# One core of attention: the second copy of q moves to ScalarE, the copy of k moves behind a subtraction, and a head's third step takes the order of its other steps

## The chip, the cores and the metric

The kernel runs on one core of a Trainium2 chip. Five engines work side by side, each through its own instructions in order: TensorE (PE: matrix products into PSUM, with its weight loads PEld), VectorE (DVE), ScalarE (ACT), GpSimd (POOL) and SyncE (SP), which here issues all transfers. They meet at semaphores that the kernel sets and waits for by hand. The metric is the device time of one execution in microseconds (us); lower is better.

## The reference

The input x is (8, 768, 32, 32) in fp32: 8 images, 768 channels, 1024 positions. It is normalised in 32 groups, goes through attention with 12 heads of 64 channels over the 1024 positions, through an output projection, and is added to x:

```python
qkv = xs @ in_proj_w.T + in_proj_b          # xs: group-normed x, (8, 1024, 768)
scores = jnp.einsum('bhqd,bhkd->bhqk', q, k) / jnp.sqrt(jnp.float32(D_HEAD))
attn = jax.nn.softmax(scores, axis=-1)
out = jnp.einsum('bhqk,bhkd->bhqd', attn, v)
out = out @ out_proj_w.T + out_proj_b
x = x + out
```

## The kernel before, in words

**Pairs, heads and steps.** Two heads of an image make a pair; there are 8 x 6 = 48 pairs, numbered 0 to 47, and 96 heads. A head has eight steps (`t` = 0 to 7, `KT` = 8), one for each block of 128 keys; a pair has 16 (`g` = 0 to 15). All engines loop over the same 768 steps `s`. The first head of a pair (g = 0 to 7) is called the even head here, the second (g = 8 to 15) the odd one. The third step of a head is t = 2, which is g = 2 or g = 10.

**One step.** TensorE makes 128 x 1024 scores into `ps_s` (L1008 and L1010, four matmuls). ScalarE takes the exponent into `work` (L659) and rounds it to `ph` (L663). VectorE adds it to the running sum of the head, `sums` (L826). GpSimd subtracts the rounded value from the exact one into `pl` (L559). Two steps later TensorE multiplies v by `ph` (L959) and by `pl` (L962) into `ps_o`: the function `values`, four matmuls. Every operand is split into a rounded high and a low part in this way, as the products are made in fp32r.

**Between them.** Each step also carries half of a projection chain (`run_chain`, L899 or L917: 9 matmuls into `ps_c`) for the next pair's q, k or v, or for the output of the image before. Steps t = 2 to 6 also make the eight products of which the next head's row maxima are taken: one product (L929, two matmuls into `ps_m`) and one maximum of it on VectorE (L750, `nmx`). There is one `ps_m`, so each product waits for the maximum before it.

**A q and k chain.** When one is done (at even g: 0, 2, 8, 10), ScalarE writes the high parts `ka` and `qa` from PSUM (L604, twice), VectorE the low parts (L723 `ka`, L714 `qb`), and GpSimd copies q's high part to the other 64 partitions (L524, semaphore `q_dup`) and k's to `kb` (L526, `k_dup`). The first of the eight products of a head waits for `q_dup`, for VectorE's low part of k, and for `inv_row` (L815) of the head before, which reads `ps_m`.

**A head's end.** Of the last head `ps_o` is read out in step t = 1: ScalarE copies half of it (L670) behind that step's exponent and rounding, then VectorE adds the other half (L837, semaphore `o_added`). The `values` of the new head's first block, which stand in step t = 2, overwrite `ps_o` and wait for `o_added`.

**Other work.** In pairs 1 to 4 of images 0 to 6 VectorE takes statistics of the next image at g = 0, 1 and 5 (L687). In an image's last pair ScalarE and VectorE normalise the next image at g = 0 to 7. In the first image there is no output chain, so its third step at g = 10 carries none.

**What sets the order.** It is written out by hand, by each engine's loop over the steps; there is no scheduler. On TensorE the third step stands apart: scores, the whole half chain, the first product for the maxima, then `values`. All other steps have scores, product, `values`, a third of the half chain, a second product, the rest.

Of the kernel before, what the change touches and what calls it, by code (L numbers as in the profile page):

```python
# [8 lines left out]
ACT = mybir.ActivationFunctionType  # L9
AX_X = mybir.AxisListType.X  # L10

P = 128
HALF = 512
D = 64
# [5 lines left out]
def conv_attention_kernel(nc, x, w_all, b_qkv, b_out, group_mean, out):  # L20
# [4 lines left out]
    NH = S // HALF  # L25
# [5 lines left out]
    LAG = 2  # L31
# [19 lines left out]
    def half_of(i):  # L51
        return slice(i * HALF, (i + 1) * HALF)


    slots = {}
    chains = [("qk", 0, 0, 0), ("qk", 0, 0, 1), ("v", 0, 0, 0), ("v", 0, 0, 1), ("qk", 0, 1, 0)]
# [20 lines left out]
    nth = {}  # L77
# [41 lines left out]
    with ExitStack() as ctx:  # L119
# [125 lines left out]
        def wait(eng, s, value):  # L245
            if value > 0:
                eng.wait_ge(s, value)
# [250 lines left out]
        @block.gpsimd  # L498
        def _(pool):
            def rstd(b):  # L500
                pool.wait_ge(gn_step, b * 4 + 4)
                nc.gpsimd.tensor_tensor(g_rstd[:], g_var[:], minus_half[:], ALU.pow).then_inc(gn_rstd, 1)

            nc.gpsimd.memset(ident[:], 0.0).then_inc(consts_set, 1)
            pool.wait_ge(consts_set, 1)
            nc.gpsimd.affine_select(out=ident[:], in_=ident[:], compare_op=ALU.not_equal, fill=1.0, base=0,
                                    pattern=[[-1, P]], channel_multiplier=1).then_inc(consts_set, 1)
            pool.wait_ge(consts_set, 2)
            nc.gpsimd.memset(minus_half[:], -0.5).then_inc(consts_set, 1)
            pool.wait_ge(consts_set, 3)  # L510
            nc.gpsimd.memset(kb[D:D + 1, :, :].bitcast(F32), 1.0).then_inc(consts_set, 1)
            pool.wait_ge(consts_set, 4)
            rstd(0)
            pool.wait_ge(gn_rstd, 1)
            pool.wait_ge(consts_in, CONSTS)

            q_bias = ball[0:D, :].rearrange("p (k u) -> p k u", u=3)[:, :, 0:2]
            nc.gpsimd.tensor_scalar(q_bias, q_bias, SCALE, None, ALU.mult).then_inc(consts_set, 1)

            def duplicate(c):  # L520

                name, n, h, i = c
                pool.wait_ge(qk_hi, 2 * nth[c])
                nc.gpsimd.tensor_copy(qa[D:P, h, half_of(i)], qa[0:D, h, half_of(i)]).then_inc(q_dup, 1)  # L524
                pool.wait_ge(q_dup, nth[c])
                nc.gpsimd.tensor_copy(kb[0:D, h, half_of(i)], ka[D:P, h, half_of(i)]).then_inc(k_dup, 1)  # L526
                pool.wait_ge(k_dup, nth[c])

            def normalise(n, i):

                pool.wait_ge(rcp_in, 32 * (n + 1))
                pool.wait_ge(o_added, 2 * (n + 1))
                nc.gpsimd.tensor_tensor(o_n[:, i, :], o_n[:, i, :], rcp[:, i, :], ALU.mult).then_inc(o_norm, 1)

            def o_low(n, i, high, low):
                pool.wait_ge(o_hi, NH * n + i + 1)
                nc.gpsimd.tensor_tensor(low, o_n[:, i, :], high.bitcast(F32), ALU.subtract).then_inc(o_lo, 1)

            for c in chains[0:2]:
                duplicate(c)  # L540

            for s in range(TILES):
                n, g = divmod(s, STEPS)
                b, pair = divmod(n, PAIRS)
                if g % 2 == 0:
                    c = slots[n][g // 2 - 1] if g else slots[n - 1][7] if n else chains[4]
                    if c and c[0] == "qk":
                        wait(pool, p_lo, s)
                        wait(pool, o_norm, NH * (n if g >= 8 else n - 1))
                        wait(pool, o_lo, NH * (n - 1) + (2 if g > 8 else 1 if g > 6 else 0))  # L550
                        duplicate(c)
                if n and g in (6, 8):
                    o_low(n - 1, g // 8, oh[:], ol[:])
                if n and g in (4, 5):
                    normalise(n - 1, g - 4)
                pool.wait_ge(p_hi, s + 1)
                pool.wait_ge(p_sum, added(s))
                wait(pool, pv, s - 1)
                nc.gpsimd.tensor_tensor(pl[:, s % 2, :], p_f[:, s % 2, :], ph[:, s % PH, :].bitcast(F32), ALU.subtract).then_inc(p_lo, 1)  # L559
                if b + 1 < B and pair == PARTS and g == 10:  # L560
                    rstd(b + 1)
                    pool.wait_ge(gn_rstd, b + 2)
            for i in range(NH):
                normalise(N - 1, i)
            for i in range(NH):
                o_low(N - 1, i, tail_last[0][:, i, :], tail_last[1][:, i, :])

        @block.scalar
        def _(act):
# [27 lines left out]
            def read_chain(c):  # L597
                name, n, h, i = c
                if name == "qk":
                    act.wait_ge(chain_done, number[c] + 1)  # L600
                    bank = ps_c[bank_of[c]]
                    col = 3 * (n % PAIRS) + h
                    for rows, dst in ((slice(D, P), ka), (slice(0, D), qa)):
                        nc.scalar.activation(dst[rows, h, half_of(i)], bank[rows, :], ACT.Identity,  # L604
                                             bias=ball[rows, col:col + 1]).then_inc(qk_hi, 1)
                elif name == "v":
                    act.wait_ge(chain_done, number[c] + 1)
                    if i == 0:
                        wait(act, v_turned, NH * n)
                    bank = ps_c[bank_of[c]]  # L610
                    col = 3 * (n % PAIRS) + 2
                    nc.scalar.activation(v_t[:, half_of(i)], bank[:], ACT.Identity, bias=ball[:, col:col + 1]).then_inc(v_read, 1)
# [72 lines left out]
        def _(dve):  # L685
# [62 lines left out]
            def maximum(hd, m, bank):  # L748
                dve.wait_ge(max_ready, KT * hd + m + 1)
                nc.vector.tensor_reduce(nmx[:, hd % 2, m:m + 1], bank[:], AX_X, ALU.max, negate=True).then_inc(max_done, 1)  # L750
# [34 lines left out]
            for s in range(TILES + 3):  # L785
# [28 lines left out]
                    wait(dve, inv_out, 16 * (hd - 1))  # L814
                    nc.vector.tensor_copy(inv_row[:], ps_m[0:KT, 0:P]).then_inc(inv_copied, 1)  # L815
                maxes = MAXES.get(t, ()) if hd + 1 < HEADS else ()
                if t != 2:
                    for m in maxes:
                        maximum(hd + 1, m, ps_m)
                if s < TILES and t:  # L820
                    dve.wait_ge(p_exp, s + 1)
                    if t == 1:
# [1 line left out]
                    else:  # L824
                        dve.wait_ge(p_sum, added(s) - 1)
                    nc.vector.tensor_tensor(sums[:], p_f[:, (s - 1) % 2, :] if t == 1 else sums[:], p_f[:, s % 2, :],  # L826
                                            ALU.add).then_inc(p_sum, 1)
                if t == 2:
                    for m in maxes:
                        maximum(hd + 1, m, ps_m)  # L830
                if c and c[0] == "qk":
                    read_q(c)
                first = D * ((hd - 1) % 2)
# [24 lines left out]
        def _(pe):  # L858
# [73 lines left out]
            def next_max(hd, m):  # L932
                if m == 0:
                    wait(pe, inv_copied, hd - 1)
                pe.wait_ge(max_done, KT * hd + m)
                max_tile(hd, m, ps_m)
# [14 lines left out]
            def values(u):  # L951
                n, h, t = u // STEPS, u // KT % 2, u % KT
                pe.wait_ge(p_hi, u + 1)
                if t == 0:
                    wait(pe, o_added, u // KT)
                    if h == 0:
                        pe.wait_ge(v_lo, NH * (n + 1))
                for i in range(NH):
                    nc.tensor.matmul(ps_o[:, half_of(i)], v[:, n % 2, t, h, :], ph[:, u % PH, half_of(i)], start=(t == 0), stop=False)  # L959
                pe.wait_ge(p_lo, u + 1)  # L960
                for i in range(NH):
                    last = nc.tensor.matmul(ps_o[:, half_of(i)], v[:, n % 2, t, h, :], pl[:, u % 2, half_of(i)], start=False,  # L962
                                            stop=(t == KT - 1))
                last.then_inc(pv, 1)
# [27 lines left out]
            for s in range(TILES + 2):  # L992
# [20 lines left out]
                if t == 2:  # L1013
                    if b + 1 < B and pair == PARTS and g == 10:
                        pe.wait_ge(gn_step, 4 * b + 8)
                    if c:
                        run_chain(c, js)
                    if maxes:
                        next_max(hd + 1, maxes[0])
                    values(s - LAG)  # L1020
                else:
                    if maxes:
                        next_max(hd + 1, maxes[0])
                    if s >= LAG:
                        values(s - LAG)
                    if c:
                        run_chain(c, js[0:1])
                    if len(maxes) > 1:
                        next_max(hd + 1, maxes[1])
                    if c:  # L1030
                        run_chain(c, js[1:])
                if hd and t == 0:

                    pe.wait_ge(p_sum, (KT - 1) * hd)
# [71 lines left out]
```

## Time and profile before

| | us |
|---|---|
| median of 3 runs (lowest to highest) | 3789.54 (3788.96 to 3789.54) |
| the profiled execution | 3788.58 |
| its span | 3786.8 |
| PE busy | 3605.5 (95%) |
| DVE busy | 2829.3 (75%) |
| POOL busy | 2458.0 (65%) |
| ACT busy | 2238.9 (59%) |

The span runs from the first to the last instruction; the execution's own time is 1.78 us longer. The granted clock of TensorE is 0.99 of full speed over the span. PE's busy time counts matmuls, whose ends are modelled, so it is read here by starts: two matmuls that follow one another start 0.23 us apart.

### The profile page before, as it was taken

The page shows a single profiled execution, that of the slowest core. Times are in us where ns is not written, and L with a number is a line of the kernel's source. Part 1 is how long each engine was busy: PE and PEld are TensorE (multiplying, and loading weights), DVE is VectorE, ACT ScalarE, POOL GpSimd, SP SyncE. Part 2 cuts the span into 40 slices and gives each one's busy share as a digit, 9 for nine tenths or more (in the row PEclk, how much of TensorE's full clock was granted, in tenths as well). Part 3 has the DMA queues.
Part 4 walks back from the last instruction along what each step waited for, and adds up shares of the span by engine and source line. Part 5 has one row for each costly group of instructions (what it writes and reads, how often), then busy time and mean ns, then how long its engine had stood idle before and what let it go on. Part 6 is the DMA issues. An engine that isn't in the chain of part 4 may idle for free.

```text
span 3786.8 us, 45153 instructions
## 1 busy us (share of the span) xinstructions
PE 3605.5 (95%) x15968; PEld 2862.4 (76%) x15968; DVE 2829.3 (75%) x2719; ACT 2238.9 (59%) x2434; POOL 2458.0 (65%) x1361
## 2 busy tenths in 40 slices
PE   6888889999999999999999999999999999999998
PEld 5666667777777777778777777877777877787876
DVE  6778877777777787777877777777777777777772
ACT  4555565556665666565655566656565656665652
POOL 2665666666776667666666676667666766676763
PEclk9999999999999999999999999999999999999999
DMA  3222233333332333233332433333333333322343
GB/s 101 91 83 88 84 116 110 103 131 117 112 111 103 130 115 123 101 127 102 126 114 90 139 115 122 98 106 135 115 113 103 106 126 111 126 95 84 120 150 125
DMA packets 184575, 423.25 MB, mean 112 GB/s; under 512 B 21920, under 2 KB 32800, under 8 KB 184352
## 3 DMA queue, kind: packets, MB, share of 16 engines
q1 hardware_dynamic: 184352, 420.37, 32.7%
q8 instruction: 128, 2.10, 0.2%
q14 instruction: 95, 0.78, 0.1%
HBM read 326.18 MB, written 93.72 MB: 111 GB/s over the span
## 4 chain that ended last, share of the span: by engine, by line
PE 74%; DVE 12%; ACT 6%; issue 4%; POOL 4%; DMA 1%; SPq 0%; POOLq 0%; DVEq 0%; ACTq 0%
PE ps_c L899 23%; PE ps_m L929 10%; PE ps_s L1010 8%; PE ps_s L1008 8%; PE ps_o L959 7%; PE ps_o L962 7%; PE ps_c L917 6%; DVE sums L826 4%; ACT work L659 3%; DVE nmx L750 2%; POOL pl L559 2%; PE ps_m L1039 2%; ACT work L670 1%; ACT ph L663 1%; DVE xl L707 1%
## 5 line engine op out<-in xcount | busy, mean ns | idle before, releaser
L559 POOL TENSOR_TENSOR pl<-work,ph 128x1024 fp32r<-128x1024 f32 x768 | 1879.1, 2447 | 1182.4 <-DVE sums L826 926.4
L659 ACT ACTIVATE work<-ps_s 128x1024 f32<-128x1024 f32 x768 | 785.3, 1023 | 1068.4 <-PE ps_s L1010 1065.1
L750 DVE TENSOR_REDUCE nmx<-ps_m 128x1 f32<-128x1024 f32 x764 | 932.5, 1221 | 360.6 <-PE ps_m L929 360.3
L826 DVE TENSOR_TENSOR sums<-sums,work 128x1024 f32<-128x1024 f32 x576 | 885.9, 1538 | 108.5 <-ACT work L659 105.6
L663 ACT ACTIVATE ph<-work 128x1024 fp32r<-128x1024 f32 x768 | 815.4, 1062 | 24.4
L929 PE MATMUL ps_m<-ka,qa 128*128 128x512 f32 x1528 | 504.7, 411 | 114.0 <-DVE nmx L750 60.9
L1008 PE MATMUL ps_s<-qa,ka 128*128 128x512 f32 x1536 | 513.2, 415 | 19.6 <-DMA qb<-max_row 18.4
L1010 PE MATMUL ps_s<-qb,kb 65*128 65x512 f32 x1536 | 488.9, 400 | 0.0
L959 PE MATMUL ps_o<-ph,v 128*128 128x512 f32 x1536 | 485.2, 397 | 2.3 <-DVE work L837 2.3
L962 PE MATMUL ps_o<-pl,v 128*128 128x512 f32 x1536 | 481.6, 395 | 3.4 <-POOL pl L559 3.4
L899 PE MATMUL ps_c<-xh,wqk_h 128*128 128x512 f32 x1152 | 453.1, 393 | 16.8 <-DVE xl L707 7.7
L929 PEld LDWEIGHTS ps_m<-ka,qa 128*128 128x128 f32 x1528 | 264.1, 190 | 251.4 <-DVE nmx L750 110.2
L899 PE MATMUL ps_c<-xl,wqk_h 128*128 128x512 f32 x1152 | 451.5, 392 | 0.0
L899 PE MATMUL ps_c<-xh,wqk_l 128*128 128x512 f32 x1152 | 451.1, 392 | 0.0
L959 PEld LDWEIGHTS ps_o<-ph,v 128*128 128x128 f32 x1536 | 292.8, 191 | 72.3 <-issue 2.7
L962 PEld LDWEIGHTS ps_o<-pl,v 128*128 128x128 f32 x1536 | 290.7, 189 | 72.2 <-POOL pl L559 5.1
L1010 PEld LDWEIGHTS ps_s<-qb,kb 65*128 65x128 f32 x1536 | 293.9, 191 | 66.4
L1008 PEld LDWEIGHTS ps_s<-qa,ka 128*128 128x128 f32 x1536 | 265.8, 191 | 82.1 <-issue 24.5
L899 PEld LDWEIGHTS ps_c<-xh,wqk_h 128*128 128x128 f32 x1152 | 217.6, 189 | 71.3 <-issue 16.5
L792 DVE TENSOR_REDUCE den<-ps_m 128x8 f32<-128x1024 f32 x96 | 117.5, 1224 | 192.3 <-PE ps_m L1039 192.3
L899 PEld LDWEIGHTS ps_c<-xh,wqk_l 128*128 128x128 f32 x1152 | 217.6, 189 | 46.3
L899 PEld LDWEIGHTS ps_c<-xl,wqk_h 128*128 128x128 f32 x1152 | 217.8, 189 | 45.3
(149 smaller groups left out, 4632.0 us busy)
## 6 DMA issues: line engine op xcount, KB each, us to landing
w_h<-wo_hi_scratch SPq DMA_DIRECT2D x86, 384.0 KB, 4.2
w_l<-wo_lo_scratch SPq DMA_DIRECT2D x86, 384.0 KB, 5.2
wqk_h<-w_hi_scratch SPq DMA_DIRECT2D x84, 384.0 KB, 4.1
wqk_l<-w_lo_scratch SPq DMA_DIRECT2D x84, 384.0 KB, 4.5
work<-inv_scratch SPq DMA_DIRECT2D x96, 256.0 KB, 3.6
o_scratch<-oh SPq DMA_DIRECT2D x94, 256.0 KB, 2.0
o_scratch<-ol SPq DMA_DIRECT2D x94, 256.0 KB, 2.3
work<-x_dram SPq DMA_DIRECT2D x90, 256.0 KB, 3.1
```

Of the source, the lines that this page charges most:

```text
L559: nc.gpsimd.tensor_tensor(pl[:, s % 2, :], p_f[:, s % 2, :], ph[:, s % PH, :].bitcast(F32), ALU.subtract).then_inc(p_lo, 1)
L659: nc.scalar.activation(p_f[:, s % 2, :], ps_s[:], ACT.Exp).then_inc(p_exp, 1)
L663: nc.scalar.activation(ph[:, s % PH, :], p_f[:, s % 2, :], ACT.Copy).then_inc(p_hi, 1)
L750: nc.vector.tensor_reduce(nmx[:, hd % 2, m:m + 1], bank[:], AX_X, ALU.max, negate=True).then_inc(max_done, 1)
L826: nc.vector.tensor_tensor(sums[:], p_f[:, (s - 1) % 2, :] if t == 1 else sums[:], p_f[:, s % 2, :], ALU.add).then_inc(p_sum, 1)
L899: last = nc.tensor.matmul(bank[:], ww[:, j, :], xx[:, j, half_of(i)], start=(j == 0 and k == 0), stop=(j == CT - 1 and k == 2))
L917: last = nc.tensor.matmul(bank[:], ww[:, j, :], oo[:, j, :], start=(j == 0 and k == 0), stop=(j == CT - 1 and k == 2))
L929: last = nc.tensor.matmul(bank[:, half_of(i)], qa[:, h, m * P:(m + 1) * P], ka[:, h, half_of(i)], start=True, stop=True)
L959: nc.tensor.matmul(ps_o[:, half_of(i)], v[:, n % 2, t, h, :], ph[:, u % PH, half_of(i)], start=(t == 0), stop=False)
L962: last = nc.tensor.matmul(ps_o[:, half_of(i)], v[:, n % 2, t, h, :], pl[:, u % 2, half_of(i)], start=False, stop=(t == KT - 1))
L1008: nc.tensor.matmul(ps_s[:, half_of(i)], ka[:, h, rows], qa[:, h, half_of(i)], start=True, stop=False)
L1010: last = nc.tensor.matmul(ps_s[:, half_of(i)], kb[0:D + 1, h, rows], qb[0:D + 1, h, half_of(i)], start=False, stop=True)
```

## The change

Three edits. On GpSimd the copy of q (L524) goes; ScalarE makes it behind its own two reads of the chain, with one instruction more per chain (192 in all). GpSimd's copy of k (L526) is issued behind the step's subtraction (L559) rather than ahead of it. And the third step of a head is given the order of the others, on TensorE (`values` first, then a third of the half chain, the product, the rest) and on VectorE (maximum before the sum).

```diff
@@ GpSimd, duplicate and the loop over the steps
                 pool.wait_ge(qk_hi, 2 * nth[c])
-                nc.gpsimd.tensor_copy(qa[D:P, h, half_of(i)], qa[0:D, h, half_of(i)]).then_inc(q_dup, 1)
-                pool.wait_ge(q_dup, nth[c])
                 nc.gpsimd.tensor_copy(kb[0:D, h, half_of(i)], ka[D:P, h, half_of(i)]).then_inc(k_dup, 1)
...
-                if g % 2 == 0:
-                    c = slots[n][g // 2 - 1] if g else slots[n - 1][7] if n else chains[4]
-                    if c and c[0] == "qk":
-                        wait(pool, p_lo, s)
...
-                        duplicate(c)
...
                 nc.gpsimd.tensor_tensor(pl[:, s % 2, :], p_f[:, s % 2, :], ph[:, s % PH, :].bitcast(F32), ALU.subtract).then_inc(p_lo, 1)
+                if g % 2 == 0:
+                    c = slots[n][g // 2 - 1] if g else slots[n - 1][7] if n else chains[4]
+                    if c and c[0] == "qk":
+                        pool.wait_ge(p_lo, s + 1)
...
+                        duplicate(c)
@@ ScalarE, read_chain
+                    act.wait_ge(qk_hi, 2 * nth[c])
+                    nc.scalar.activation(qa[D:P, h, half_of(i)], qa[0:D, h, half_of(i)], ACT.Copy).then_inc(q_dup, 1)
@@ VectorE
-                if t != 2:
-                    for m in maxes:
-                        maximum(hd + 1, m, ps_m)
+                for m in maxes:
+                    maximum(hd + 1, m, ps_m)
...
-                if t == 2:
-                    for m in maxes:
-                        maximum(hd + 1, m, ps_m)
@@ TensorE
                 if t == 2:
                     if b + 1 < B and pair == PARTS and g == 10:
                         pe.wait_ge(gn_step, 4 * b + 8)
-                    if c:
-                        run_chain(c, js)
-                    if maxes:
-                        next_max(hd + 1, maxes[0])
+                elif maxes:
+                    next_max(hd + 1, maxes[0])
+                if s >= LAG:
                     values(s - LAG)
...
+                if c:
+                    run_chain(c, js[0:1])
+                if t == 2 and maxes:
+                    next_max(hd + 1, maxes[0])
+                if len(maxes) > 1:
+                    next_max(hd + 1, maxes[1])
+                if c:
+                    run_chain(c, js[1:])
```

TensorE, third step of the odd head of pair 20, before. `ps_s` are the scores, `ps_c` the half chain, `ps_m` the product for the maxima, `ps_o` the `values`:

```order
L1008 MATMUL ps_s<-qa,ka 128x512 x2
L1010 MATMUL ps_s<-qb,kb 128x512 x2
L917 MATMUL ps_c<-ohs,w_h 128x512
...
L917 MATMUL ps_c<-ohs,w_l 128x512
L929 MATMUL ps_m<-ka,qa 128x512 x2
L959 MATMUL ps_o<-ph,v 128x512 x2
L962 MATMUL ps_o<-pl,v 128x512 x2
L1008 MATMUL ps_s<-qa,ka 128x512 x2
```

And now (the lines have other numbers):

```order
L1004 MATMUL ps_s<-qa,ka 128x512 x2
L1006 MATMUL ps_s<-qb,kb 128x512 x2
L955 MATMUL ps_o<-ph,v 128x512 x2
L958 MATMUL ps_o<-pl,v 128x512 x2
L913 MATMUL ps_c<-ohs,w_h 128x512
...
L913 MATMUL ps_c<-ohs,w_l 128x512
L925 MATMUL ps_m<-ka,qa 128x512 x2
L913 MATMUL ps_c<-ohs,w_h 128x512
...
L1004 MATMUL ps_s<-qa,ka 128x512 x2
```

`values` moved from the end of the step to directly behind the scores. Nine matmuls stood between the scores and the product, now seven do, and six of the chain stand behind the product.

VectorE at the same place, before. `work<-ps_o,work` is the addition at a head's end, `sums` the running sum, `nmx` a maximum:

```order
L837 TENSOR_TENSOR work<-ps_o,work 64x1024
L723 SCALAR_TENSOR_TENSOR ka<-ps_c,ball,ka 64x512
L815 COPY inv_row<-ps_m 8x128
L826 TENSOR_TENSOR sums<-sums,work 128x1024
L750 TENSOR_REDUCE nmx<-ps_m 128x1
L714 SCALAR_TENSOR_TENSOR qb<-ps_c,ball,qa 64x512
L750 TENSOR_REDUCE nmx<-ps_m 128x1 x2
```

And now:

```order
L833 TENSOR_TENSOR work<-ps_o,work 64x1024
L723 SCALAR_TENSOR_TENSOR ka<-ps_c,ball,ka 64x512
L815 COPY inv_row<-ps_m 8x128
L750 TENSOR_REDUCE nmx<-ps_m 128x1
L825 TENSOR_TENSOR sums<-sums,work 128x1024
L714 SCALAR_TENSOR_TENSOR qb<-ps_c,ball,qa 64x512
L750 TENSOR_REDUCE nmx<-ps_m 128x1 x2
```

The step's maximum moved ahead of its sum; all else stands as it was.

## Rows read from the trace of the kernel before

**Rows 1.** The page, part 1: busy us, share of the span, instructions.

```profile
PE 3605.5 (95%) x15968; PEld 2862.4 (76%) x15968; DVE 2829.3 (75%) x2719; ACT 2238.9 (59%) x2434; POOL 2458.0 (65%) x1361
```

**Rows 2.** PE's waits: line, waited for, total us, times, longest.

```profile
PE ps_m L929 <- POOL qa L524: 37.7, 41, 3.7
...
PE ps_m L929 <- DVE inv_row L815: 15.3, 33, 1.6
...
PE ps_o L959 <- DVE work L837: 2.3, 1, 2.3
```

**Rows 3.** Timeline of pair 24, even head, steps t = 1, 2: start, us, engine, line.

```profile
1924.70 0.63 PE L1010 MATMUL ps_s<-qb,kb 65*128 65x512 f32 x2
...
1925.37 1.03 ACT L659 ACTIVATE work<-ps_s 128x1024 f32<-128x1024 f32 x1 [1.68 <-PE ps_s L1010]
...
1926.43 1.06 ACT L663 ACTIVATE ph<-work 128x1024 fp32r<-128x1024 f32 x1
...
1927.52 1.02 ACT L670 ACTIVATE work<-ps_o 64x1024 f32<-64x1024 f32 x1
...
1928.16 0.71 PE L1008 MATMUL ps_s<-qa,ka 128*128 128x512 f32 x2
...
1928.57 1.23 DVE L837 TENSOR_TENSOR work<-ps_o,work 64x1024 f32<-64x1024 f32 x1 [0.91 <-ACT work L670]
...
1929.18 0.40 PE L899 MATMUL ps_c<-xh,w_h 128*128 128x512 f32 x1
...
1929.27 0.69 ACT L604 ACTIVATE qa<-ps_c,ball 64x512 fp32r<-64x512 f32 x1
...
1931.24 0.62 PE L929 MATMUL ps_m<-ka,qa 128*128 128x512 f32 x2
...
1932.60 0.62 PE L1008 MATMUL ps_s<-qa,ka 128*128 128x512 f32 x2
```

**Rows 4.** Timeline of pair 20, even head (with statistics), third step.

```profile
1620.70 0.71 PE L1008 MATMUL ps_s<-qa,ka 128*128 128x512 f32 x2
...
1623.87 0.28 DVE L815 COPY inv_row<-ps_m 8x128 f32<-8x128 f32 x1
...
1624.20 0.73 PE L929 MATMUL ps_m<-ka,qa 128*128 128x512 f32 x2 [0.26 <-DVE inv_row L815]
...
1625.32 1.22 DVE L750 TENSOR_REDUCE nmx<-ps_m 128x1 f32<-128x1024 f32 x1
...
1625.69 0.62 PE L1008 MATMUL ps_s<-qa,ka 128*128 128x512 f32 x2
...
1626.46 0.73 DVE L714 SCALAR_TENSOR_TENSOR qb<-ps_c,ball,qa 64x512 fp32r<-64x512 f32 x1
```

**Rows 5.** Timeline of pair 20, odd head, third and fourth step.

```profile
1658.32 0.71 PE L1008 MATMUL ps_s<-qa,ka 128*128 128x512 f32 x2
...
1658.73 1.22 DVE L837 TENSOR_TENSOR work<-ps_o,work 64x1024 f32<-64x1024 f32 x1 [0.28 <-ACT work L670]
...
1661.81 0.70 PE L929 MATMUL ps_m<-ka,qa 128*128 128x512 f32 x2 [0.22 <-POOL qa L524]
...
1663.25 0.62 PE L1008 MATMUL ps_s<-qa,ka 128*128 128x512 f32 x2
...
1664.84 1.22 DVE L750 TENSOR_REDUCE nmx<-ps_m 128x1 f32<-128x1024 f32 x1 [0.31 <-PE ps_m L929]
...
1666.26 0.63 PE L929 MATMUL ps_m<-ka,qa 128*128 128x512 f32 x2
```

**Rows 6.** The instructions of L524, GpSimd's copy of q: min/median/max ns.

```profile
L524 POOL CAST qa<-qa x192: 604/607/1691, 28.5 to 3668.7; 64x512 fp32r<-64x512 f32 x192
```

**Rows 7.** Timeline, longest waits of L929: pair 7 odd, pair 23 even and odd.

```profile
675.96 0.69 PE L929 MATMUL ps_m<-ka,qa 128*128 128x512 f32 x2 [1.33 <-POOL qa L524]
...
1849.58 0.70 PE L929 MATMUL ps_m<-ka,qa 128*128 128x512 f32 x2 [1.65 <-POOL qa L524]
...
1894.19 0.70 PE L929 MATMUL ps_m<-ka,qa 128*128 128x512 f32 x2 [1.78 <-POOL qa L524]
```

More of the change, by code:

```diff
@@ L544, in _ @@
                 b, pair = divmod(n, PAIRS)
-                if g % 2 == 0:
-                    c = slots[n][g // 2 - 1] if g else slots[n - 1][7] if n else chains[4]
-                    if c and c[0] == "qk":
-                        wait(pool, p_lo, s)
-                        wait(pool, o_norm, NH * (n if g >= 8 else n - 1))
-                        wait(pool, o_lo, NH * (n - 1) + (2 if g > 8 else 1 if g > 6 else 0))
-                        duplicate(c)
                 if n and g in (6, 8):
@@ L559, in _ @@
                 nc.gpsimd.tensor_tensor(pl[:, s % 2, :], p_f[:, s % 2, :], ph[:, s % PH, :].bitcast(F32), ALU.subtract).then_inc(p_lo, 1)
+                if g % 2 == 0:
+                    c = slots[n][g // 2 - 1] if g else slots[n - 1][7] if n else chains[4]
+                    if c and c[0] == "qk":
+                        pool.wait_ge(p_lo, s + 1)
+                        wait(pool, o_norm, NH * (n if g >= 8 else n - 1))
+                        wait(pool, o_lo, NH * (n - 1) + (2 if g >= 8 else 0))
+                        duplicate(c)
                 if b + 1 < B and pair == PARTS and g == 10:
@@ L1015, in _ @@
                         pe.wait_ge(gn_step, 4 * b + 8)
-                    if c:
-                        run_chain(c, js)
-                    if maxes:
-                        next_max(hd + 1, maxes[0])
+                elif maxes:
+                    next_max(hd + 1, maxes[0])
+                if s >= LAG:
                     values(s - LAG)
[L1021 to L1031, printed above, removed]
+                if c:
[6 more added lines that the diff above has]
+                    run_chain(c, js[1:])
                 if hd and t == 0:
```

## The prediction

> **What bounds the kernel now.** I began with the page's engine shares: TensorE is busy 95% of the span, the next engine 75% [rows 1]. So the end moves only with what TensorE does and waits for, and the change takes no matmul away. Next I read TensorE's list of waits. Its first product of each head (L929) waited 37.7 us in 41 cases for GpSimd's copy of q and 15.3 us in 33 cases for `inv_row` [rows 2]: both lie in the third step, and the change aims at them. The same list holds a line that looks like nothing: `values` (L959) waited for VectorE's addition L837, which sets `o_added`, once, for 2.3 us. I therefore went to the timeline of the third step, to see how much cover that wait has.
>
> In pair 24 the even head's third step starts at 1928.16 and the next at 1932.60: 4.44 us, and nothing is waited for [rows 3]. Give times from the step's start. The scores take 1.02; L837 runs from 0.41 to 1.64; the chain's nine matmuls go from 1.02 to 3.08, then the product, and `values` last. `o_added` comes at 1.64, with more than 1.8 us in hand. That cover is the nine matmuls, and the change takes them from ahead of `values`.
>
> **The new wait.** `values` now stands behind the scores at 1.02, and L837 ends at 1.64. A semaphore takes some 0.06 more: `inv_row` ends at 1624.15 and the product that waits for it starts at 1624.20 [rows 4]. So `values` starts at 1.70: a wait of 0.68. It isn't chance. From the scores of step t = 1, ScalarE's exponent, its rounding, its copy L670 and VectorE's L837 come one behind another: L1010 starts at 1924.70, L837 ends at 1929.80, 5.10 later, while TensorE gets from that L1010 to the place of `values` in 4.48 (1929.18) [rows 3]. Nothing in the change shortens this chain, and each of 95 heads' ends has it; the odd head of pair 20 has the same 0.41 to 1.63 [rows 5].
>
> What stands behind it: `values` 0.92 (four matmuls by 0.23), a third of the half chain 0.69, the product 0.46, the other six 1.38. After a wait TensorE loses a little more: from the late product to the next step are 1.49 in pair 20's even head and 1.44 in its odd one [rows 4, 5], against 1.36 without a wait [rows 3]. I take 0.10; in 88 steps, and a second time in 28, that makes some 12 us of the sum below. The product stands at 1.70 + 0.10 + 0.92 + 0.69 = 3.41, and the step is 3.41 + 0.46 + 1.38 = 5.25 long; I use 5.24.
>
> The Trainium skill ("TensorE: Matmul & The Clock Gate", on the 16 sub-arrays) has TensorE's queue pull weight loads ahead of matmuls in flight, by which a restart might cost nothing. The rows show 0.08 to 0.13; by the rule the sum below would be some 12 us smaller.
>
> **Is the product still late?** At 3.41 it needs three things. ScalarE's reading of q ends at 1929.96, which is 1.80 [rows 3]; the added copy has the same 64 x 512 elements. No row shows it on ScalarE; the ends are GpSimd's 0.61 for the same copy [rows 6] and ScalarE's 0.69 from PSUM [rows 3]. I take 0.69: done at 2.5, and 0.9 of cover. `inv_row` ends at 2.74 without statistics but at 3.45 with them [rows 4], so in those heads the product waits to 3.51 and restarts with another 0.10: step 5.44. The ScalarE instruction itself delays the exponent behind it by at most 0.69, 192 times. In the third step the exponent then ends at 2.49 + 1.03 = 3.52, and TensorE meets it only in the next step's scores, at 5.24; a head's first step has the same instructions ahead of its exponent. So it costs nothing; without this cover the cost would be 192 x 0.69 = 132 us. GpSimd's copy of k is wanted at the next head's first step, at least six steps on: nothing. GpSimd saves 192 copies that hold nobody once q comes from elsewhere. SyncE's queue gets the same waits in the same order, and no transfer is moved.
>
> **The third steps, by kind.** In pair 20's heads they are 4.99 with statistics [rows 4] and 4.93 in the odd head [rows 5]. The latter is 0.49 over 4.44 where the row's idle time is 0.22, so I add 0.27 to an idle time to get a step's loss.
>
> Even heads: 12 (pair 0 of images 1 to 6, all of image 7) go from 4.44 to 5.24, +9.6. The 28 with statistics (four pairs of seven images) go from 4.99 to 5.44, +12.6. The 7 last pairs wait 1.65 for q now [rows 7], which ScalarE brings late (normalisation stands ahead); the copy then comes about as late, but six chain matmuls stand behind the product where `values` stood, two more: +0.3 each, +2.1. Pair 0 has no head to finish and loses its wait: -1.6. Sum +22.7.
>
> Odd heads: 22 ordinary ones go from 4.93 to 5.24, +6.8. In five the copy of q met VectorE's sum and took 1.69 instead of 0.61 [rows 6], and the product waited 1.33 [rows 7], a step of 6.04: -0.8 each, -4.0. Six last pairs wait 1.78 [rows 7], a step of 6.49: -1.25 each, -7.5; the seventh had no wait, +0.8. Two have half the wait, +1.3. Six in pair 4 wait for the group statistics at the place of `o_added`, and get 0. In image 0 (five) there is no chain: the third step gets shorter by 0.9 and VectorE gives it back in the fourth, 0. Pair 47 has no next head, 0. Sum -2.6. So the odd heads pay for themselves, and the even ones pay in full.
>
> **The fourth step.** VectorE now takes the maximum before the sum. The maximum starts 0.67 behind the product, at 4.08; sum and low part of q follow, each starting about 1.14 behind the one before (1625.32 to 1626.46 [rows 4]), then 0.66: VectorE is free at 7.02, which is 1.78 into the fourth step. Today its first maximum starts at 1.59 there (1664.84), and the second product stands at 3.01 (1666.26) [rows 5]. A maximum that starts at 1.78 ends at 3.00, plus 0.06: 0.05 late and 0.10 for the restart. I take 0.15 in the 12, and 0.10 in 28 even and 30 odd heads, whose fourth steps have some of it now: 1.8 + 2.8 + 3.0 = +7.6. The bounds are 0 (VectorE gets there in time) and 0.35 a head (no overlap of its instructions), 0 to +25.
>
> **Sum.** 22.7 - 2.6 + 7.6 = +27.7. The profiled execution took 3788.58, of which 1.78 lie outside the span and stay; 3816.3. The median of the runs is 0.96 above it: 3817 for what is measured. Bounds: without restarts (12 less) and without the fourth step's term, +8; with 0.35 a head there and 0.2 more at `o_added`, about +60, but the rows put the truth near the middle.
>
> **Rivals.** (1) *More than that, 3834.* GpSimd's copy of k now stands behind the subtraction of step t = 0, just where VectorE wants the head's first sum. Where the two meet today one of them takes 1.69 instead of 0.61 [rows 6]. If this delays the sum, L837 comes later and so does `values`. VectorE waits 0.91 for ScalarE ahead of L837 in even heads but 0.28 in odd ones [rows 3, 5]; a copy of 0.61 behind which the sum stands overruns that by 0.33, in 48 heads: +16. It decides from 0.28 on. Against it: the copies that stood ahead of that subtraction are gone, so it starts earlier. The Trainium skill ("SBUF — State Buffer", "Who interferes with whom") says that a VectorE instruction with two SBUF inputs and a GpSimd instruction that reads SBUF exclude one another for a whole instruction. The longest row of the copy agrees.
>
> (2) *No change, 3790 to 3797.* The wait for `o_added` comes, but restarts cost nothing, the fourth step holds, and the last pairs gain 1 us more each from a less loaded GpSimd: 27.7 - 12 - 7.6 - 7 = +1. For it: the large waits that go are real. Against it: each of three terms would have to be at its end.
>
> (3) *Faster, 3743.* One mechanism: `o_added` is there when TensorE comes, because the scores of t = 1 or ScalarE's three instructions run ahead, and every third step takes 4.44. Gain: 28 x 0.55 + 22 x 0.49 + 5 x 1.6 + 6 x 2.05 = 46. It decides where L837 ends before 0.96, 0.68 earlier than now. The large idle times in rows 7 speak for a gain; the same end of L837 in three heads of different pairs speaks against it.
>
> (4) The change doesn't do what it says: with statistics the product hangs on `inv_row`, not on q, so the new copy frees nothing there. That is in the sum.
>
> **How the numbers follow.** The sum as worked out 0.72, with a range of its own of 3803 to 3831; rival 1 0.13; rival 2 0.10; rival 3 0.05. Leaving out rival 3 and the ends of the others, the range is 3799 to 3836. About 0.2% (7.6 us) is what a measurement of this kernel tells from no change: faster 0.05, same 0.09, slower 0.86.
>
> **What would show it.** In the trace after: `values` waiting for L837 (its new line) some 90 times, about 0.6 each, near 60 us in all; the waits for q's copy gone; for `inv_row` left in the heads with statistics; a third step of 5.2 in heads that have 4.44 or 4.93 now; fourth steps near 5.0. If `values` waits less than 20 us in total the forecast is wrong at its root. If it waits 60 but the time is unchanged, restarts and the fourth step are mis-sized.

## The result and the profile after

The changed kernel takes 3827.32 us in the median of four runs (3826.04 to 3828.95) beside 3789.54 (3788.96 to 3790.14) of the kernel before: the ratio is 1.0107, with a 95% interval of 1.0094 to 1.0120. It is slower by 38 us. The forecast was 3817 with a range of 3799 to 3836.

The page of the changed kernel, busy us by engine; it answers to [rows 1]:

```profile
PE 3636.5 (95%) x15968; PEld 2860.0 (75%) x15968; DVE 2820.6 (74%) x2719; ACT 2379.6 (62%) x2626; POOL 2332.6 (61%) x1169
```

As many matmuls and as many instructions on VectorE as before. 140 us more of ScalarE and 125 less of GpSimd are mostly the copy of q, and neither engine bounds the kernel: that the sums look better on GpSimd says nothing of the time.

TensorE's waits in the changed kernel (line, waited for, total us, times, longest); they answer to [rows 2]:

```profile
PE ps_m L925 <- DVE nmx L750: 61.4, 50, 3.7
PE ps_o L955 <- issue: 26.1, 47, 0.6
PE ps_o L955 <- DVE work L833: 26.1, 41, 2.3
...
PE ps_m L925 <- ACT qa L605: 4.9, 4, 1.2
PE ps_m L925 <- DVE inv_row L815: 4.4, 3, 1.9
```

The product's waits for q's copy (37.7 us) and `inv_row` (15.3) have shrunk to 4.9 and 4.4. In their place `values` (L955) waits 26.1 us in 41 cases for the addition L833, and 26.1 us in 47 cases for "issue". Those 47 look like something else and are not: they are the even heads, and in the timeline their `values` starts just behind the end of L833 like the odd heads'. A line "issue" only says that the profile found no releaser. Some 52 us in 88 waits stand where one wait of 2.3 us stood; that one is still among them.

Timeline of pair 24, even head, third and fourth step (start, us, engine, line); the third step answers to [rows 3]:

```profile
1945.51 0.71 PE L1004 MATMUL ps_s<-qa,ka 128*128 128x512 f32 x2
...
1945.92 1.23 DVE L833 TENSOR_TENSOR work<-ps_o,work 64x1024 f32<-64x1024 f32 x1 [0.52 <-ACT work L670]
...
1947.25 0.70 PE L955 MATMUL ps_o<-ph,v 128*128 128x512 f32 x2 [0.56 <-issue]
...
1948.92 0.61 PE L925 MATMUL ps_m<-ka,qa 128*128 128x512 f32 x2
...
1949.57 1.22 DVE L750 TENSOR_REDUCE nmx<-ps_m 128x1 f32<-128x1024 f32 x1 [1.33 <-PE ps_m L925]
...
1950.73 0.62 PE L1004 MATMUL ps_s<-qa,ka 128*128 128x512 f32 x2
...
1950.83 1.22 DVE L825 TENSOR_TENSOR sums<-sums,work 128x1024 f32<-128x1024 f32 x1
...
1951.97 0.73 DVE L714 SCALAR_TENSOR_TENSOR qb<-ps_c,ball,qa 64x512 fp32r<-64x512 f32 x1
...
1952.63 1.20 DVE L750 TENSOR_REDUCE nmx<-ps_m 128x1 f32<-128x1024 f32 x1
...
1953.89 0.73 PE L925 MATMUL ps_m<-ka,qa 128*128 128x512 f32 x2
...
1955.84 0.61 PE L1004 MATMUL ps_s<-qa,ka 128*128 128x512 f32 x2
```

L833 ends at 1947.15, 1.64 into the step, where L837 ended before. `values` starts 0.10 behind it, 0.72 later than its place. The product stands at 3.41 and the step is 5.22 long (4.44 before). In the fourth step VectorE runs maximum, sum, low part of q, maximum in one go from 1949.57; the next product finds that second maximum ended at 1953.83 and starts at 1953.89, 3.16 into the step, where it stood at 2.96 in the same head before and at 3.01 in [rows 5]. That step is 5.11 long (4.79 before).

The odd head of pair 20, which answers to [rows 5]:

```profile
1674.80 0.70 PE L955 MATMUL ps_o<-ph,v 128*128 128x512 f32 x2 [0.60 <-DVE work L833]
...
1676.50 0.62 PE L925 MATMUL ps_m<-ka,qa 128*128 128x512 f32 x2
...
1678.36 0.63 PE L1004 MATMUL ps_s<-qa,ka 128*128 128x512 f32 x2
...
1681.49 0.74 PE L925 MATMUL ps_m<-ka,qa 128*128 128x512 f32 x2
...
1683.45 0.62 PE L1004 MATMUL ps_s<-qa,ka 128*128 128x512 f32 x2
```

Here the profile does name L833 for the same wait (0.60). The third step, which began at 1673.03, is 5.33 long, the fourth 5.09.

By steps, each step's length summed over all pairs from the starts of the scores in the two timelines: the work ahead of the first step +1.5, third steps of even heads +21.2, of odd heads -4.5, fourth steps of even heads +5.5, of odd heads +13.4, all other steps together +0.9; in all 38.0, which is 3826.58 less 3788.58, the times of the two profiled executions.

### The profile page after: what moved, and what is told of

It is laid out like the page before. It is cut to its first block, busy times and chain, and to the rows that moved or that the text cites. A ratio compares the mean times of both kernels' runs of the same rounds, so it can differ in the third digit from the quotient of the medians.

```text
span 3824.8 us, 45153 instructions
## 1 busy us (share of the span) xinstructions
PE 3636.5 (95%) x15968; PEld 2860.0 (75%) x15968; DVE 2820.6 (74%) x2719; ACT 2379.6 (62%) x2626; POOL 2332.6 (61%) x1169
## 4 chain that ended last, share of the span: by engine, by line
PE 80%; DVE 9%; issue 5%; ACT 4%; DMA 1%; POOL 0%; SPq 0%; POOLq 0%; ACTq 0%; DVEq 0%
PE ps_c L895 26%; PE ps_m L925 10%; PE ps_o L955 8%; PE ps_s L1004 8%; PE ps_s L1006 8%; PE ps_c L913 8%; PE ps_o L958 8%; PE ps_m L1031 2%; DVE sums L825 2%; DVE nmx L750 2%; ACT work L659 2%; DVE work L833 2%; ACT work L670 1%; DVE xl L707 1%; PE ps_c L944 1%
## 5 line engine op out<-in xcount | busy, mean ns | idle before, releaser
L659 ACT ACTIVATE work<-ps_s 128x1024 f32<-128x1024 f32 x768 | 788.5, 1027 | 950.8 <-PE ps_s L1006 943.1
L825 DVE TENSOR_TENSOR sums<-sums,work 128x1024 f32<-128x1024 f32 x576 | 875.2, 1519 | 105.1 <-ACT work L659 102.1
L955 PE MATMUL ps_o<-ph,v 128*128 128x512 f32 x1536 | 491.8, 401 | 54.8 <-issue 26.1
L955 PEld LDWEIGHTS ps_o<-ph,v 128*128 128x128 f32 x1536 | 285.3, 191 | 155.0 <-issue 88.0
```

The lines of the kernel that those rows point to most:

```text
L659: nc.scalar.activation(p_f[:, s % 2, :], ps_s[:], ACT.Exp).then_inc(p_exp, 1)
```

## The experiments

Eight kernels ran in two groups, each group on one chip beside runs of the kernel before. The chips differ a little: the kernel before took 3794.76 in the first group, 3786.93 in the second, and 3789.54 beside the changed kernel, which had run ahead of both. So ratios are compared.

| kernel | median us | ratio to before | 95% interval |
|---|---|---|---|
| the changed one | 3827.32 | 1.0107 | 1.0094 to 1.0120 |
| copies only | 3797.75 | 1.0010 | 1.0000 to 1.0019 |
| order only | 3835.09 | 1.0108 | 1.0091 to 1.0125 |
| changed, sum first on VectorE | 3814.98 | 1.0057 | 1.0042 to 1.0072 |
| changed, readout first on ScalarE | 3782.80 | 0.9970 | 0.9960 to 0.9980 |
| changed, low part of q first | 3794.81 | 1.0021 | 1.0012 to 1.0031 |
| changed, third of the chain ahead | 3800.79 | 1.0039 | 1.0024 to 1.0054 |
| changed, four edits | 3741.32 | 0.9881 | 0.9867 to 0.9896 |
| before, only k's copy moved | 3778.80 | 0.9981 | 0.9971 to 0.9990 |

**The change in two halves.** The first two kernels take the change apart. Copies only:

```diff
@@ the changed kernel: TensorE's and VectorE's third step as before (VectorE's lines shown)
-                for m in maxes:
-                    maximum(hd + 1, m, ps_m)
+                if t != 2:
+                    for m in maxes:
+                        maximum(hd + 1, m, ps_m)
...
+                if t == 2:
+                    for m in maxes:
+                        maximum(hd + 1, m, ps_m)
```

> Only the two edits on the copies (q's second copy on ScalarE, k's behind the subtraction); the third step keeps its old order on TensorE and VectorE. Theory A (the loss is the new place of `values`, the copies only help): even heads keep 4.44 and 4.99 us in the third step, odd ones fall from 4.93 to about 4.45, the five at 6.05 and six at 6.45 to 4.45 as well; together about -31 us, so 3758 (3750 to 3766), faster than both. Rival B (the copies themselves cost: the ScalarE instruction delays exponents, or the copy of k blocks VectorE's sum and so L837): not below 3785, and if they carry the whole loss 3827.

And order only:

```diff
@@ the kernel before, with the changed third step on TensorE and VectorE (part of TensorE's lines shown)
-                    if c:
-                        run_chain(c, js)
-                    if maxes:
-                        next_max(hd + 1, maxes[0])
+                elif maxes:
+                    next_max(hd + 1, maxes[0])
+                if s >= LAG:
                     values(s - LAG)
```

> Only the order of the third step on TensorE and VectorE; both copies stay on GpSimd where they were. Theory A: `values` waits about 0.6 us for the addition at a head's end in some 90 heads, third steps 5.24 and 5.44 (even) and 5.3 (odd), fourth steps 5.09; 3822 to 3835. Rival B: near the kernel before, 3780 to 3800.

Order only gave 1.0108, as much as the whole change: it alone makes the loss, as theory A has it. But copies only gave 1.0010 where theory A wanted a gain of 31 us. Its third steps did what was expected (odd heads 4.48, before 4.93). What was gained there came back one step later: fourth steps of odd heads took 5.52 where before they took 4.87. It isn't that the gain only moved on: even heads without statistics kept their third step (4.43) and their fourth still went from 4.83 to 5.53. With statistics it went from 4.93 to 4.98 only. The timeline of copies only, pair 20, odd head, third and fourth step:

```profile
1659.14 0.71 PE L1008 MATMUL ps_s<-qa,ka 128*128 128x512 f32 x2
...
1660.97 0.63 ACT L605 ACTIVATE qa<-qa 64x512 fp32r<-64x512 f32 x1
...
1661.62 1.03 ACT L659 ACTIVATE work<-ps_s 128x1024 f32<-128x1024 f32 x1
...
1662.25 0.62 PE L929 MATMUL ps_m<-ka,qa 128*128 128x512 f32 x2
...
1662.68 1.23 DVE L826 TENSOR_TENSOR sums<-sums,work 128x1024 f32<-128x1024 f32 x1 [0.81 <-ACT work L659]
...
1663.63 0.61 PE L1008 MATMUL ps_s<-qa,ka 128*128 128x512 f32 x2
...
1663.83 1.22 DVE L750 TENSOR_REDUCE nmx<-ps_m 128x1 f32<-128x1024 f32 x1
...
1665.10 0.73 PE L929 MATMUL ps_m<-ka,qa 128*128 128x512 f32 x2 [0.38 <-DVE nmx L750]
...
1669.14 0.62 PE L1008 MATMUL ps_s<-qa,ka 128*128 128x512 f32 x2
```

ScalarE's new copy (L605) puts the exponent (L659) to 1661.62, 2.48 into the step, where it stood at 1.70. VectorE's sum waits 0.81 for it and starts at 1662.68. The maximum of a product that was made at 1662.25 starts behind the sum only, at 1663.83, and the next product, due 0.93 into the fourth step, waits 0.38 and starts at 1.47. So my theory that the copies only help fell, and in its place stood theory D: ScalarE's copy costs as much as it delays the exponent, since the sum hangs on that and the maximum on the sum. Its test is the kernel before with k's copy alone moved, and q's left on GpSimd:

```diff
@@ the kernel before, GpSimd
                 nc.gpsimd.tensor_copy(qa[D:P, h, half_of(i)], qa[0:D, h, half_of(i)]).then_inc(q_dup, 1)
                 pool.wait_ge(q_dup, nth[c])
-                nc.gpsimd.tensor_copy(kb[0:D, h, half_of(i)], ka[D:P, h, half_of(i)]).then_inc(k_dup, 1)
...
                 nc.gpsimd.tensor_tensor(pl[:, s % 2, :], ..., ALU.subtract).then_inc(p_lo, 1)
+                if g % 2 == 0:
+                    ...
+                        duplicate_k(c)
```

> Only k's copy is moved behind the subtraction; q's copy stays on GpSimd ahead of it and the third step is the old one. With the run of the two copy edits alone it tells what ScalarE's copy does. Theory D (ScalarE's copy delays its exponent by 0.65, VectorE's sum waits for that, the maximum for the sum and the next product for the maximum): here the fourth step of odd heads is 4.87 and of even ones 4.82 and 4.93 as before, where the copy edits gave 5.52; third steps 4.9 to 5.0; time as before within 5 us. Rival (the move of k's copy costs the fourth step): 5.5 there too.

The ratio was 0.9981 (0.9971 to 0.9990), the fourth steps 4.83 to 4.92 in even heads and 4.86 to 4.88 in odd ones. So the move of k's copy doesn't make the 5.52, which is left to ScalarE's copy; by itself it gains 7 us, a little more than the 5 that I had allowed. The largest difference of its timeline is the odd third step: 4.79 for 4.93, and none of the five of 6.05. In the even heads without statistics the third step grew from 4.44 to 4.65. Beside copies only (1.0010) the ratio also says what q's copy costs on ScalarE in the old order: some 11 us.

**Is it the wait for the addition?** The waits in the list after could cover another that would show once they go. Two kernels take this wait away from its two ends. One makes `o_added` earlier:

```diff
@@ the changed kernel, ScalarE
                     nc.scalar.activation(p_f[:, s % 2, :], ps_s[:], ACT.Exp).then_inc(p_exp, 1)
+                if hd and t == 1:
+                    ...
+                    nc.scalar.activation(o_n[first:first + D, :, :]..., ps_o[D - first:P - first, :],
+                                         ACT.Copy).then_inc(bot, 1)
                 if s < TILES:
                     act.wait_ge(p_exp, s + 1)
                     wait(act, pv, s - 2)
                     nc.scalar.activation(ph[:, s % PH, :], p_f[:, s % 2, :], ACT.Copy).then_inc(p_hi, 1)
-                if hd and t == 1:
-                    ...
```

> The changed kernel, but ScalarE reads out `ps_o` at a head's end (L670) ahead of that step's rounding (L663) instead of behind it, so the addition L833 and `o_added` come 1.06 us earlier. Theory A: the wait of `values` goes (it had 0.56 to 0.60), the restart with it, and the fourth step gets its slack back: third steps near 4.45, fourth 4.85 to 4.9; 12 x 0.8 + 28 x 1.0 + 35 x 0.88 = 68 less, and 17 in the fourth steps: 3742 (3735 to 3760). Rival C (the wait only covers another one, such as GpSimd's late subtraction or `inv_row`): the third step stays above 5.0 and the time above 3800.

The other gives the cover back, with `o_added` as late as it is:

```diff
@@ the changed kernel, TensorE
+                if t == 2 and c:
+                    run_chain(c, js[0:1])
                 if s >= LAG:
                     values(s - LAG)
-                if c:
+                if t != 2 and c:
                     run_chain(c, js[0:1])
```

> The changed kernel, but in the third step TensorE runs a third of the half chain (3 matmuls, 0.69 us) ahead of `values`, so the product stands where it stood in the changed kernel and only the cover is back. Theory A: `values` comes to 1.71, L833 ends at 1.63, the wait of 0.56 to 0.60 falls under 0.1; third steps 5.24 and 5.34 fall to about 4.6, the heads with statistics stay near 5.4 because the product hangs on `inv_row` at 3.45; the fourth steps stay 5.09. That is 12 x 0.65 + 35 x 0.7 = 32 less than the changed kernel, ratio to before near 1.002. Rival C (the wait is not on L833): third steps unchanged, 1.0107.

Both took nearly all of the wait away. TensorE's list has 4.7 us in 5 cases for L833 with the third of the chain ahead, and 1.8 us in 2 cases with the readout first. With the third of the chain ahead the ratio is 1.0039 and with the readout first 0.9970, which is 26 and 52 us under the changed kernel, where I had expected 32 and 85. The third steps went to 4.75 with the chain ahead (5.45 with statistics), not to 4.6: in pair 20's odd head `values` stands at 1.78, so it still comes just behind the end of L833 at 1.64. The readout missed by more, and its trace tells why. Timeline with the readout first, pair 20, odd head, its last readout (t = 1), third and fourth step:

```profile
1651.46 2.40 POOL L550 TENSOR_TENSOR pl<-work,ph 128x1024 fp32r<-128x1024 f32 x1 [1.02 <-ACT ph L671]
...
1653.36 1.59 DVE L825 TENSOR_TENSOR sums<-work 128x1024 f32<-128x1024 f32 x1 [0.53 <-ACT work L659]
...
1654.86 1.21 DVE L833 TENSOR_TENSOR work<-ps_o,work 64x1024 f32<-64x1024 f32 x1
...
1656.22 0.70 PE L955 MATMUL ps_o<-ph,v 128*128 128x512 f32 x2
...
1657.92 0.62 PE L925 MATMUL ps_m<-ka,qa 128*128 128x512 f32 x2
...
1659.78 0.63 PE L1004 MATMUL ps_s<-qa,ka 128*128 128x512 f32 x2
...
1659.83 1.23 DVE L825 TENSOR_TENSOR sums<-sums,work 128x1024 f32<-128x1024 f32 x1
...
1662.90 0.73 PE L925 MATMUL ps_m<-ka,qa 128*128 128x512 f32 x2
```

`o_added` came 0.65 earlier in the odd head, not 1.06. GpSimd's subtraction (1651.46 to 1653.86) held VectorE's sum back: L825 took 1.59 instead of 1.22, and L833 started behind it. `values` stands at 1.13 and has lost 0.1 still, the third step is 4.69. In heads with statistics it stays at 4.98, as the product hangs on `inv_row`. And the fourth step stayed 5.09, although the third had shortened by 0.64. That last point decides what the fourth step's term is.

**The fourth step.** Two kernels change only VectorE's order in the third step. One restores the old one, sum before maximum:

```diff
@@ the changed kernel, VectorE
-                for m in maxes:
-                    maximum(hd + 1, m, ps_m)
+                if t != 2:
+                    for m in maxes:
+                        maximum(hd + 1, m, ps_m)
```

> The changed kernel with VectorE's old order in the third step (sum before maximum); TensorE's order stays new. If the fourth step's 5.09 us comes from the maximum being followed by sum and low part of q on VectorE, it falls back to 4.84 to 4.93, third steps stay 5.24, 5.44, 5.34: about -0.2 x 85 = -17, 3810 (3804 to 3816). If the fourth step is slow for TensorE's order or for something else, no change: 3824 to 3830.

The other keeps the maximum first but makes q's low part ahead of it:

```diff
@@ the changed kernel, VectorE
+                if t == 2 and c and c[0] == "qk":
+                    read_q(c)
                 for m in maxes:
                     maximum(hd + 1, m, ps_m)
...
-                if c and c[0] == "qk":
+                if t != 2 and c and c[0] == "qk":
                     read_q(c)
```

> The changed kernel, but in the third step VectorE makes q's low part (L714) ahead of the maximum, while it idles for TensorE's product, instead of behind maximum and sum. Theory A: the fourth step's 5.09 us is one run of VectorE's work between two products (maximum, sum, low part, maximum), so with the low part out of it the fourth step falls to 4.85 to 4.9 and the third stays 5.24, 5.44, 5.34: about -0.22 x 85 = -18, so 18 below the changed kernel on the same scale, ratio to before near 1.006. Rival (the fourth step is slow for another reason): ratio 1.0107 as it is.

Sum first: 1.0057, 19 us less than the changed kernel, with the fourth steps at 4.82, 4.86 and 4.85 and the third unchanged at 5.25, 5.45 and 5.33. Low part first: 1.0021, 33 us less, fourth steps 4.85 in all ordinary kinds. The expectations were 17 and 18. The first agrees. The second kernel gains more than the ordinary heads' 0.24 a step: some 5 us stand in other steps, and in image 0 (4.90 to 4.12 in odd fourth steps) and in the last pairs (6.35 to 5.60 in even ones) the fourth step shortened too.

With the sum first, ScalarE's copy delays the exponent as it did in copies only, and the fourth step stays short. Timeline, pair 20, odd head, whose third step runs from 1669.51 to 1674.84:

```profile
1673.06 1.23 DVE L826 TENSOR_TENSOR sums<-sums,work 128x1024 f32<-128x1024 f32 x1 [0.82 <-ACT work L659]
...
1674.20 1.22 DVE L750 TENSOR_REDUCE nmx<-ps_m 128x1 f32<-128x1024 f32 x1
```

The sum waits 0.82 for the exponent, and the maximum stands behind it at 4.69, as in copies only. But TensorE's step is 5.33 long now instead of 4.49, so the maximum ends at 1675.42, before the next product is due at 1675.77.

Timeline with the low part first, pair 24, even head:

```profile
1926.87 0.74 DVE L714 SCALAR_TENSOR_TENSOR qb<-ps_c,ball,qa 64x512 fp32r<-64x512 f32 x1
...
1927.54 0.63 PE L927 MATMUL ps_m<-ka,qa 128*128 128x512 f32 x2
...
1928.20 1.23 DVE L750 TENSOR_REDUCE nmx<-ps_m 128x1 f32<-128x1024 f32 x1 [0.59 <-PE ps_m L927]
...
1929.34 1.22 DVE L827 TENSOR_TENSOR sums<-sums,work 128x1024 f32<-128x1024 f32 x1
...
1929.36 0.61 PE L1006 MATMUL ps_s<-qa,ka 128*128 128x512 f32 x2
...
1930.95 1.22 DVE L750 TENSOR_REDUCE nmx<-ps_m 128x1 f32<-128x1024 f32 x1 [0.39 <-PE ps_m L927]
...
1932.37 0.62 PE L927 MATMUL ps_m<-ka,qa 128*128 128x512 f32 x2
...
1934.21 0.62 PE L1006 MATMUL ps_s<-qa,ka 128*128 128x512 f32 x2
```

The low part fills the time in which VectorE waited for the product. Behind the maximum stands only the sum, the second maximum starts 1.59 into the step as soon as its product is there, and the next product stands at 3.01. The fourth step is 4.85. So the fourth step was long because between one product and the next VectorE had maximum, sum, low part and maximum to do, and nothing that comes earlier in the step changes that distance.

**A version that beats both.** The edits that these runs point to together: the readout first, a third of the chain ahead of `values`, the low part of q first, and VectorE's statistics moved out of the step that `inv_row` closes:

```diff
-    STAT_STEPS = (0, 1, 5)
+    STAT_STEPS = (0, 5, 6)
```

> A candidate that should beat both: the changed kernel with ScalarE's readout ahead of its rounding, a third of the half chain ahead of `values`, q's low part ahead of the maximum, and VectorE's statistics at g = 0, 5, 6 instead of 0, 1, 5. Theory A: nothing is waited for in a third step: 4.45 to 4.6 in all kinds but the last pairs, fourth steps 4.85 to 4.9. Against before: 28 x 0.45 + 22 x 0.4 + 5 x 1.5 + 6 x 1.9 + 3 = -43, ratio 0.989. If a further wait takes over (ScalarE's later rounding, GpSimd's later subtraction), 0.995 or more.

It took 3741.32 us: 0.9881 of the kernel before (0.9867 to 0.9896), 45 us faster, and 86 us under the changed kernel by the ratios. Its third step, pair 20, even head, the kind with statistics in the image:

```profile
1597.02 1.23 DVE L835 TENSOR_TENSOR work<-ps_o,work 64x1024 f32<-64x1024 f32 x1
...
1597.07 0.71 PE L1006 MATMUL ps_s<-qa,ka 128*128 128x512 f32 x2
...
1598.79 0.62 PE L957 MATMUL ps_o<-ph,v 128*128 128x512 f32 x2
...
1599.06 0.28 DVE L815 COPY inv_row<-ps_m 8x128 f32<-8x128 f32 x1
...
1599.37 0.74 DVE L714 SCALAR_TENSOR_TENSOR qb<-ps_c,ball,qa 64x512 fp32r<-64x512 f32 x1
...
1599.69 0.68 PE L927 MATMUL ps_m<-ka,qa 128*128 128x512 f32 x2
...
1601.59 0.62 PE L1006 MATMUL ps_s<-qa,ka 128*128 128x512 f32 x2
...
1606.44 0.61 PE L1006 MATMUL ps_s<-qa,ka 128*128 128x512 f32 x2
```

L835 ends at 1598.25, half a microsecond before `values` wants it; `inv_row` ends at 1599.34, before the product at 1599.69; the step is 4.52 (4.99 before, 5.44 after), the fourth 4.85. No run moved the statistics alone, so what each of the four edits adds here isn't shown. The last pairs got worse in the even third step (7.98 against 6.54 before) and better in the fourth (5.25 against 6.56).

## Why the prediction was right, and where it was off

**The new wait** came as forecast: some 90 waits of 0.6, 52 us in all where I had said near 60, with L833 at 0.41 to 1.64 in every head that I had read. Its size was off by little: `values` stood at 1.73 to 1.77 instead of 1.70, since it starts 0.10 to 0.14 behind the end of L833, not 0.06.

**The third steps** came out at 5.24 (forecast 5.24) in 12 even heads, 5.44 (5.44) in 28, and 5.33 (5.24) in the odd ones. Even heads +21.2 (forecast +22.7), odd heads -4.5 (-2.6). In image 0's odd heads the third step shortened by 0.7 and the fourth gave back 0.95, near the forecast 0. Their 3.7 us is in the -4.5 but not in the forecast's -2.6; without it the odd heads come to -0.8.

**The fourth step** is the term that was mis-sized: +18.9 measured, +7.6 forecast. The two don't cover the same heads, as 4.8 of the 18.9 is what image 0's odd heads gave back. In the heads that have the term, +15.8 stands against +7.6, and that is most of the difference between 27.7 and 38.0. It was too small in two ways. Odd heads with it were 41, not 30. And it was larger than I had put it: I had let sum and low part start 1.14 behind one another and the second product be 0.05 late. The sum started 1.26 behind the maximum, the second maximum ended at 3.10 into the step, and the product stood at 3.16. So steps of 4.82, 4.93 and 4.87 became 5.10, 5.09 and 5.09, where I had put 4.97, 5.03 and 4.97. My upper bound (0.35 a head) held. The runs with another order on VectorE show that this term, about half of the loss, comes from VectorE's half of the reorder and not from TensorE's.

**ScalarE's copy costs nothing** was right for this kernel by luck of its company, and its reason was wrong. Order only, which has no such copy, shows the same fourth steps (5.10, 5.08 and 5.09). I looked at who waits for the delayed exponent on TensorE only. VectorE's sum waits for it too, and with the sum ahead of the maximum and TensorE's old order this reaches TensorE: 0.65 in the fourth step of a head without statistics, by which the copies alone gain nothing. TensorE's longer third step is enough to hide this, as the run with the sum first shows. In the changed kernel the maximum doesn't stand behind the sum either; whether that alone would hide it wasn't run.

**Left out:** 1.5 us ahead of the first step. ScalarE's copies of the first chains are not the cause: sum first, readout first and low part first have them too, and there the first step starts within 0.4 us of the kernel before. It is TensorE's clock. From 44.4 to 50.0 us the granted clock is 0.72 in the changed kernel and 1.00 in the kernel before; the first matmuls of the chain that starts at 44.37 follow one another by 0.43 us instead of 0.23, as at the lower of its two levels (1.2 beside 2.4 GHz). TensorE had been idle for 1.49 us before them, and for 1.48 in the kernel before, so why the clock fell in one and not in the other stays open. Copies only, third of the chain ahead and the four edits show the same drop (0.70) and the same 1.5 to 1.7 us.

**The rivals.** (1) The copy of k behind the subtraction did collide with the head's first sum: it took 1.49 us in pairs 20 (odd head) and 24 (even head), against 0.61 alone, but it was the copy that stood behind the sum. VectorE still idled 0.5 ahead of L833, so the end of a head was not later. That they exclude one another agrees with the Trainium skill ("SBUF — State Buffer", "Who interferes with whom"). The time lies between the sum as worked out and this rival's 3834, and the rival's mechanism is not why. (2) and (3) fell with the wait. Restarts do cost: the product of 1953.89 in pair 24 is followed by the next matmul 0.57 later, not 0.46. The Trainium skill's rule ("TensorE: Matmul & The Clock Gate", on the 16 sub-arrays), by which weight loads are pulled ahead, does not take this away here: the measurement decides.

The 53 us that the product waited for q's copy and `inv_row` are down to 9. The change paid for that with 52 us of a wait that stood covered, with 28 late products where `inv_row` still holds them and six chain matmuls now follow, and with 19 us in the next step.

## What to carry to other kernels

A wait that a list shows once may be held off only by what stands ahead of it: before moving an instruction forward, look up when each of its semaphores is set, not whether it waits today. For a resource that two engines hand back and forth, like the one bank here, add up what the slower engine does between two uses; moving the first use doesn't change that distance, taking an instruction out of it does. When an instruction is delayed, follow every reader of its result, not only those on the bounding engine.

## What the runs showed of the hardware

The time from the end of a VectorE instruction to the start of the matmul that waited for it was 0.06 us for `inv_row`; for the addition that `values` waits for it was 0.10 in even heads and 0.14 to 0.15 in nearly all odd ones. On VectorE the sum started 1.25 to 1.26 behind the maximum where that maximum followed `inv_row` directly (94 heads of the changed kernel, and as many with the readout first), and 1.14 where q's low part stood between the two (low part first); why wasn't tried. ScalarE's copy of 64 x 512 elements took 0.63 us, beside GpSimd's 0.61.
